# Attention stage: the keys' sum placed ahead of the first norm's normalisations, and the tokens' lower part ahead of the second norm's statistics, on VectorE

### What does this kernel compute?

```python
q, k, v = x @ Wq + bq, x @ Wk + bk, x @ Wv + bv
Q, K = elu(q) + 1, elu(k) + 1
KV, Ksum = (K * v).sum(tokens), K.sum(tokens)
V = Q * KV / (Q * Ksum + EPS_Z)
x = layernorm(gelu(V @ Wo + bo) + x, ln1_s, ln1_b)
h = gelu(x @ Wf1 + bf1)
x = layernorm(gelu(h @ Wf2 + bf2) + x, ln2_s, ln2_b)
```

### What was edited?

In VectorE's step of the loop two pieces are moved. The low part of the tokens, until now at the start of the next step, follows directly on the high part, ahead of the second norm's statistics; the wait for the high part goes with it. The keys' sum stands ahead of the first norm's normalisations and the wait for their power, no longer behind them. No work is added or left out.

```diff
-            if there[5]:
-                dve.wait_ge(x1_hi_done, done(at - 5))
-                dve.tensor_tensor(x1_lo[:, :], xw[:, seq(n, 5), :], x1_hi[:, :].bitcast(F32), ALU.subtract).then_inc(x1_split, 1)
             if there[4]:
                 dve.wait_ge(t1_mm, done(at - 4))
...
-            if there[4]:
-                dve.wait_ge(rs1_done, done(at - 4))
-                dve.wait_ge(u1_mm, done(at - 5))
-                norm(T1, xn1, 0, xn1_done)
             if there[1]:
                 one = bass.ds(seq(n, 1), 1)
                 dve.wait_ge(ek_done, done(at - 1))
                 dve.wait_ge(kv_done, done(at - 2))
                 dve.scalar_tensor_tensor(out=kk[:, :], in0=ex[:, 1, :], scalar=1.0, in1=re[:, 1, :],
                                          op0=ALU.min, op1=ALU.add, accum_out=ksum[:, one]).then_inc(k_done, 1)
+            if there[4]:
+                dve.wait_ge(rs1_done, done(at - 4))
+                dve.wait_ge(u1_mm, done(at - 5))
+                norm(T1, xn1, 0, xn1_done)
...
                 dve.tensor_copy(x1_hi[:, :], xw[:, k, :]).then_inc(x1_hi_done, 1)
+                dve.wait_ge(x1_hi_done, done(at - 4))
+                dve.tensor_tensor(x1_lo[:, :], xw[:, k, :], x1_hi[:, :].bitcast(F32), ALU.subtract).then_inc(x1_split, 1)
             if there[6]:
                 dve.wait_ge(t2_mm, done(at - 6))
                 layer_stats(dve, g, tiles(T2), st[:, 1], mv[:, 1], bn2_done, done(at - 6), mv2_done)
```

### What did one profiled run look like?

One profiled execution on the slowest core, in us unless ns is written; L12 is line 12 of the kernel. 1 busy time (PEld: TensorE's weight loads), 2 busy tenths in 40 slices (PEclk: granted clock), 3 DMA queues, 4 the chain that ended last, 5 costly groups with the idle time before them and its releaser, 6 DMA issues. The chain is left out here.

```text
span 3813.5 us, 94289 instructions
## 1 busy us (share of the span) xinstructions
PE 3521.6 (92%) x25840; PEld 2441.2 (64%) x25841; DVE 3201.1 (84%) x10926; ACT 2885.7 (76%) x6075; POOL 2017.1 (53%) x2310
## 2 busy tenths in 40 slices
PE   7999859679999999999999995999999989999997
PEld 5777648535555555555555663777777567777755
DVE  6888656559998989898989994999998889999976
ACT  2333435489999999999999994899997479999944
POOL 1322337645555555555455554777775267777712
PEclk9999979889999999999999997999999999999998
DMA  1000121200000000000000000000000000000001
GB/s 33 10 11 10 41 70 51 74 20 2 8 2 7 2 7 2 7 2 7 2 7 2 4 1 34 1 0 0 0 0 7 0 3 0 0 0 0 0 0 45
DMA packets 58047, 45.11 MB, mean 12 GB/s; under 512 B 7389, under 2 KB 51490, under 8 KB 57762
## 3 DMA queue, kind: packets, MB, share of 16 engines
q1 hardware_dynamic: 53282, 34.06, 3.0%
q0 software_dynamic: 4608, 9.45, 0.9%
HBM read 30.38 MB, written 13.11 MB: 11 GB/s over the span
## 5 line engine op out<-in xcount | busy, mean ns | idle before, releaser
L270 PE MATMUL bank<-a_hid,a_w_f 128*128 128x512 f32 x1024 | 525.4, 596 | 0.0
L965 ACT ACTIVATE l_pb<-l_sm,l_nmx,l_rs 128x128 f32<-128x128 f32 x1024 | 494.4, 493 | 0.1
L380 ACT ACTIVATE a_hid<-bank,a_cols 128x512 f32<-128x512 f32 x512 | 347.4, 687 | 73.4 <-PE bank L46 71.9
L416 DVE TENSOR_SCALAR a_xn<-bank,a_mv,a_rstd 128x128 f32<-128x128 f32 x1024 | 347.6, 401 | 16.0 <-POOL a_rstd L494 5.9
L44 PE MATMUL bank<-a_x_lo,a_w_f_hi 128*128 128x512 f32 x512 | 345.3, 674 | 15.2 <-DVE a_x_lo L424 13.9
L494 POOL TENSOR_TENSOR a_rstd<-a_ve,a_mhalf 128x4 f32<-128x4 f32 x256 | 319.6, 1248 | 21.3
L492 POOL TENSOR_SCALAR a_ve<-a_mv 128x4 f32<-128x4 f32 x256 | 71.8, 281 | 417.0 <-DVE a_mv L75 417.0
L505 POOL TENSOR_TENSOR a_y<-a_ffo,xw_all 128x512 f32<-128x512 f32 x128 | 195.8, 1530 | 143.8 <-ACT a_ffo L386 143.5
L1058 DVE CUSTOM_DVE_ANT_0 l_sm<-bank,l_band 128x128 f32<-128x128 f32 x1024 | 233.4, 283 | 35.6 <-PE bank L819 33.2
L509 POOL TENSOR_TENSOR a_y<-a_att,xw_all 128x512 f32<-128x512 f32 x128 | 165.0, 1289 | 169.1 <-ACT a_att L398 169.1
L70 DVE BATCH_NORM_STATS2 a_st<-bank 128x6 f32<-128x128 f32 x1024 | 226.4, 281 | 22.2 <-PE bank L255 17.7
(11 more groups left out here) (309 smaller groups left out, 11289.8 us busy)
## 6 DMA issues: line engine op xcount, KB each, us to landing
l_xt<-in_L_attn_hidden_states SPq DMA_DIRECT2D x64, 64.0 KB, 1.7
x_tok<-xw_all SPq DMA_DIRECT2D x16, 256.0 KB, 2.3
gn_y<-y_tok SPq DMA_DIRECT2D x16, 256.0 KB, 2.8
a_w_f<-in_L_attn_Wf SPq DMA_DIRECT2D x16, 256.0 KB, 2.8
out_x<-n_xn SPq DMA_DIRECT2D x16, 256.0 KB, 2.3
ex_w<-in_L_ffn_W SPq DMA_DIRECT2D x8, 256.0 KB, 4.7
l_w_qkv<-in_L_ffn_wqkv SPq DMA_DIRECT2D x2, 768.0 KB, 4.4
ex_xin<-x_tok,src_all POOLq DMA_INDIRECT x72, 2.6
```

What stands on the lines that cost most here:

```text
L270: return pe.matmul(bank[:, F, :], w_f2[:, f, :], hid[:, f, :], start=(f == 0), stop=(f == FT - 1))
L380: act.activation(hid[:, f, :], bank[:, H + f % 2, :], ACT.Gelu_apprx_tanh, bias=col_f1(b, f)).then_inc(h_done, 1)
L416: last = dve.tensor_scalar(dst[:, c, :], tiles(src)[:, c, :], mv[:, i, c, 0:1], rstd[:, i, c:c + 1], ALU.subtract, ALU.mult)
L965: a = act.activation(pb[:, c % 2, h, :], sm[:, h, :], ACT.Exp, bias=nmx[:, h:h + 1], scale=rs[:, cc, h:h + 1], accum_out=psum[:, c % 2, h: ...
```

### How fast was the old version?

| what | value |
|---|---|
| three runs, median | 3813.66 us (3813.44 to 3815.4) |
| the profiled execution: its time, its span | 3815.31 us, 3813.5 us |
| busy share of the span: TensorE, VectorE, ScalarE, GpSimd | 92%, 84%, 76%, 53% |
| busy from 1400 to 1500 us: TensorE, VectorE, ScalarE, GpSimd | 97.53, 88.38, 92.92, 47.78 us |
| TensorE's granted clock from 1500 to 2500 us | 0.97 of full |
| starts of Wo's product in two steps that follow one another | 1758.03 and 1769.44 us |
| start of the weight loads for the transposes of the first norm's result, in a step about 2005 us | 2008.79 us |

### What happened to the run time?

About level: a run takes 0.43% less time than it did.

The kernel takes 3798.56 us in the median after the change (3796.24 to 3802.89), against 3814.84 us before in the same series: a ratio of 0.9957, with an interval of [0.9947, 0.9968]. That is 16.3 us less. The profiled execution's span is 3796.0 us against 3813.5 us, at the same granted clock of 0.97.

What follows compares the result with a forecast made beforehand. TensorE was taken to bound the attention stage at 11.41 us a step against a mean of 11.55 us; of 18 us at most, some 15 us would come back. Predicted 3798 us, range 3784 to 3814.

Steps and rivals of the forecast that it cites:

- The sum: Attention stage: mean step 11.55 us against TensorE's free 11.41 us over 127 steps; 18 us at most, say 15 us back.
- the long waits for the low part: TensorE's visible waits for the low part, 13.9 us in 7 places, counted inside the 18 us of the ordinary steps.
- a little more at the blocks' boundaries: Where one block follows another: perhaps a little gain beyond the expected 15 us, without a figure.
- the waits sit at the low part: Ordinary steps: TensorE's product started right after the late low part, at 2014.67; the high part had ended at 2012.11.
- the place chosen for it frees the ordinary steps: Low part some 0.1 us after the high part, ending about 1.6 us earlier, removes the ordinary steps' wait; 18 us at most.
- Freed VectorE time is not itself time of the kernel: Attention stage: time saved on VectorE does not by itself shorten the kernel, as TensorE bounds it.
- the freed time: VectorE gains 0.7 to 1.0 us a step, as the keys' sum mostly escapes GpSimd's addition ahead of the normalisations.
- The costs that were foreseen: Second norm's normalisation may wait some 0.3 us for GpSimd's power; first norm's result 0.7 to 0.9 us later, before its transposes.
- The way to slower that was named: First norm's result slips past its transposes as VectorE meets GpSimd's other addition; 0.1 us a step, 3826 us; slower 0.07.

### Why was the prediction right in its sum and wrong in two steps?

**The sum held, in part by luck.** The prediction took TensorE's free step as 11.41 us and the mean step as 11.55 us, and called 18 us the most that could come back and 15 us likely. 16.3 us came back (3814.84 to 3798.56 us), and the ordinary steps now take 11.40 or 11.41 us, the first behind each turn of the outer loop 11.56 to 11.59 us. But the mean step did not measure what was lost. It takes in the first step and the last three, where the pipeline fills and drains; together they are 8.6 us shorter than four free steps, and hid a part of the loss. The other steps stood 30.2 us above the free step, and 13.7 us of that is still there. The prediction also counted the long waits for the low part among the ordinary steps, and expected only a little more at the blocks' boundaries. But 13.7 us of those waits lie at the six places where the outer loop turns from one block to the next, and 8.6 of the 16.5 us by which the steps got shorter came from there.

**The main cause.** TensorE no longer stops for the low part of the tokens: it had waited 13.9 us for it in 7 places, and now one weight load waits, for 0.2 us. The low part was late in two places. At the six turns of the outer loop, which runs over the blocks, VectorE stands still for 3 us; before, the low part came behind that gap, and TensorE waited 2.2 us for it. The excess of the six steps with a turn over a free step of 11.41 us fell, all six together, from 22.0 to 13.4 us. In the ordinary steps behind each turn VectorE was late by some tenths of a microsecond; their excess fell from 8.2 to 0.3 us. Together this is 16.5 us.

**That the waits sit at the low part was right; that the place chosen for it frees the ordinary steps was wrong.** With the low part moved up alone, ahead of the second norm's statistics, the kernel took 3839.46 us, 24.6 us more than before. The turns did get shorter, by 6.7 us, but the steps behind them went to 12.05 us, and the other steps' excess grew by 32.7 us. TensorE, no longer held at the low part, ran on until VectorE's next late results held it. VectorE was by then so late that the queries' minimum, which clips the exponential of q on the way to Q, came just after the start of GpSimd's addition to the attention's output; it took 1.53 us in place of 0.42 us, and this repeated itself for eight steps. With the minimum moved out of that addition's way, behind the keys' product, and the low part where it was, the kernel took 3803.24 us, 36 us less. That the minimum's place was the cost is shown; how much of it was the collision, and how much the minimum's own 0.42 us ahead of the keys' product, is not. With the low part alone moved to the end of the step, behind the statistics and ahead of the loop's turn, the kernel took 3797.65 us, 17.2 us less than before: moving the low part was enough, but not to the place that the change gave it.

**"Freed VectorE time is not itself time of the kernel" was the other step that failed.** With the keys' sum moved alone the kernel took 3803.57 us, 11.3 us less than before, and the ordinary steps came to 11.39 to 11.43 us with the low part still at its old place. VectorE was nearly full in the steps before: in one of 11.74 us, from 2000.29 to 2012.03 us, it ran without a stop but for 0.4 us at the inner loop's turn and the pauses inside the statistics. So the low part was late because VectorE was late, and a keys' sum of 0.68 us, where it had taken 1.05 us in the mean and 1.69 us in that step, brought it forward enough. That it gained by escaping GpSimd's addition, and not by filling the wait of the normalisations that now follow it, rests on the trace: the keys' sum and the small product behind it got 57.5 us shorter together, the normalisations' idle time 8.7 us. With the low part alone at the end of the step, the keys' sum was held even more, 1.18 us in the mean, but those 0.4 us of idle time were gone, and the ordinary steps came to 11.41 us as well. That freed time was the reason there too, and not the low part's place alone, is not shown. A bound engine and the engine that feeds it can both be at their limit; the prediction gave the bound to TensorE alone and so put the gain of the ordinary steps down to the wrong move. It also sized the freed time too high: 0.7 to 1.0 us a step, where the keys' sum got shorter by 0.37 us in the mean, as 61 of its 128 instructions had been held.

**What each move is worth.** The keys' sum alone brings 11.3 us, nearly all of it in the ordinary steps. The low part on top of it brings about 5 us more by the medians (3803.57 to 3798.56 us; the intervals of their ratios overlap); in the traces it is 6.8 us less at the turns. The turns' shortening by the low part, placed ahead of the statistics, is much the same with and without the keys' sum (6.8 and 6.7 us). With the low part there, it is only with the keys' sum moved as well that VectorE is early enough behind the turn for the minimum to come ahead of the addition (2047.32 against 2048.57 us in an ordinary step after the change).

**The costs that were foreseen came, mostly at the turns.** The second norm's normalisation was expected to wait some 0.3 us for GpSimd's power, as its statistics come later. The normalisations waited for it in 33 places, 13.2 us in all: 0.26 to 0.28 us in three steps of each block, and most of the rest while the pipeline fills and drains. The first norm's result was expected 0.7 to 0.9 us later; TensorE's products waited for the norms' results in 12 places, 13.0 us in all, where it had been 5.8 us before. Of this 4.7 us lie at the six turns, where there had been no such wait; the ordinary steps were spared.

**The way to slower that was named was real, but on another path.** The prediction saw VectorE collide with GpSimd's other addition instead and the first norm's result come late, at 0.1 us a step and 3826 us. With the low part moved alone that collision came, through the keys' product that TensorE waits for: it cost 0.64 us a step in the eight steps behind each turn, and the kernel took 3839.46 us. In the kernel after, the minimum met that addition in one of 128 steps.

**The collision itself.** In these traces VectorE's instructions with two inputs from SBUF, and the minimum over an SBUF tile, end only after a GpSimd addition that started 0.15 us or more before them, while the normalisations out of PSUM are not delayed (1.36 us for four, beside the addition). With starts closer together either can go first: 95 keys' sums, all traces together, that started up to 0.14 us behind the addition took their 0.7 us, and then the addition took 1.8 to 2.0 us in place of 1.3 us. The Trainium skill, in "SBUF — State Buffer", section "Who interferes with whom", says that a VectorE instruction with two SBUF inputs, or in a mode that takes two ports, and a GpSimd instruction that reads SBUF share one pair of ports, and that the one that issues first keeps it for the whole instruction. The trace agrees: the keys' sum ended 0.55 us after the addition's end in one step and took 0.68 us in the steps where it came first.

### What carries over to other kernels?

When one engine waits for a late result of another that is itself nearly full, look for what makes the second one late. Here an instruction held by GpSimd's use of SBUF, moved to where it comes ahead of it, was worth 11.3 us, and the late result itself, put last in the step and ahead of the loop's turn, 17.2 us. A wait that is taken away lets the waiting engine run on and shifts all later meetings of engines; the low part alone, put ahead of the statistics, cost 24.6 us in that way, so two moves that help together have to be tried apart. And what another engine waits for is best put ahead of an outer loop's turn, not behind it: in the four kernels that did so, the excess of the six turns was 10.6 to 16.4 us, where it had been 22.0 us.

### What did the runs show of the hardware?

At each turn of the outer loop VectorE idled for 2.4 to 3.3 us and ScalarE for 2.0 to 2.3 us, with nothing in the trace that they waited for. In the window from 1771 to 1777 us of the kernel before, the instruction queue moved 3 packets, and from 1800 to 1810 us, in ordinary steps, none. The Trainium skill, in "Runtime: NRT & Kernel Launch", section "Instruction fetch mechanics", says that a taken branch to a target outside the engine's instruction window has to fetch it by DMA first. The packets agree with it; that they are the cause was not tried.

In the eight steps behind each turn of the outer loop, the inner loop's turn cost VectorE 0.3 to 0.4 us when small instructions stood last in the step, and none when the low part (0.66 us) did.

An instruction that makes one value per partition was held like a large one: the small product behind the keys' sum takes 0.16 us alone, and it took 1.26 us when GpSimd's addition had started 0.03 us before it, in the kernel that holds this addition until the keys' sum is done.
